# A selective scan between two matmul stages: matmuls, gathers, a softplus and a store change places

### Which function is being tuned?

```python
# x = x + conv(ln_c(x)); then tokens t = t + ffn(ln_t(t))
xz = silu(einsum('oc,bchw->bohw', in_proj_w, x) + in_proj_b)
x_ssm, res, gate = split(xz, 3, axis=1)
xf = silu(conv1d(x_ssm, dw_w, taps=3) + dw_b)
x_h = gather_last(xf per head, perm)               # perm: argsort of a score per token, one per head
dbc = einsum('oc,bcn->bon', dbc_w, xf) + dbc_b
dt = softplus(dbc[:, :, 0]); B_t = dbc[:, :, 1:1+S]; C_t = dbc[:, :, 1+S:]    # all gathered by perm
# scan over 1024 tokens, A = -exp(A_log):
h = exp(dt_t * A) * h + (dt_t * B_t) * x_t ;  y_t = sum_s h * C_t ;  y = y + D * x
y = gather_last(y, argsort(perm)) * silu(gate) + res
conv = silu(einsum('oc,bchw->bohw', out_proj_w, y) + out_proj_b)
# ffn: g = softmax(t @ gate_w + gate_b), values under 0.1 dropped, the rest rescaled to sum 1
out = sum over e of g[:, e] * (t @ expert_w[e] + expert_b[e])
```

### Which lines change?

In the loop over chunks TensorE does the token-time matmuls of the next chunk (`times_of`) ahead of products 1 to 3. GpSimd gathers the rows of chunk 3 ahead of the scan, as it did those of chunks 0 to 2, and computes the softplus of batch 7 in pieces behind the adds of chunks 0, 1 and 2. The rows of batch 7 are stored in chunk 3 and not in chunk 2. The second buffer of scattered rows is zeroed half by VectorE and half by ScalarE ahead of the scan and not by VectorE within chunk 0. In batch 6, GpSimd issues its last scatters of the token order first; the softplus of batch 6 begins ahead of chunk 0's masked times. In chunk 15 the output projection stands behind product 3 and the first y, and the residual two decays earlier. The 8 gathers of the second half of batch 0 (before: 3, 2 and 3 of them in chunks 13 to 15) all come behind chunk 15. In step 0 the normalised tiles, logits and first expert matmuls stand around the last two y, GpSimd adds the second half's residual ahead of 8 gathers, and the gathers of the second half of batch 1 are issued right behind.

```diff
@@ -451,6 +452,8 @@
                 sync.wait_ge(bc_stored.sem, bc_stored.at(c.q, 16))
+                if c.q == 1:
+                    sync.wait_ge(cr_zero[1], 2)
                 part_waits(sync)
@@ -485,7 +488,7 @@
                 if b == NB - 1:
-                    sync.wait_ge(cr_zero, 1)
+                    sync.wait_ge(cr_zero[0], 1)
                     sync.wait_ge(kbd_zero, 3)
@@ -502,14 +505,12 @@
                 if q + 1 < CHUNKS:
-                    if q == 0:
-                        sync.wait_ge(cr_zero, 3)
-                    else:
+                    if q:
                         sync.wait_ge(bc_full[1].sem, bc_full[1].at(q - 1, 3))
...
                     store_y(Chunk(q - 1))
-                if q == 2:
+                if q == 3:
                     store_rows(NB - 1)
@@ -604,18 +605,25 @@
-            def softplus_back(b):
+            def softplus_series(b):
...
                 own.settle()
-                for k in range(TERMS - 2, 0, -1):
+                return own
+
+            def softplus_terms(own, hi, lo):
+
+                for k in range(hi, lo, -1):
                     own.did(pool.tensor_tensor(sp[:, 4, :], sp[:, 4, :], sp[:, 3, :], ALU.mult))
...
                     own.settle()
+
+            def softplus_sum(own):
+
                 own.did(pool.tensor_tensor(sp[:, 4, :], sp[:, 4, :], sp[:, 3, :], ALU.mult))
@@ -623,6 +631,9 @@
                 own.end()
+
+            def steps_and_rows(b):
+
                 half = TPH * HEADS
@@ -634,6 +645,12 @@
+            def softplus_back(b):
+                own = softplus_series(b)
+                softplus_terms(own, TERMS - 2, 0)
+                softplus_sum(own)
+                steps_and_rows(b)
+
             def low_experts(j):
@@ -650,11 +667,11 @@
             def batch(b):
+                if b == NB - 2:
+                    scatter_order(1, 1)
                 if b:
...
                 deviations(b + 1)
-                if b == NB - 2:
-                    scatter_order(1, 1)
                 if b:
@@ -691,13 +708,15 @@
             gather_rows(Chunk(1))
+            softplus_front(NB - 2)
             up_to_token(Chunk(0))
-            softplus_front(NB - 2)
             softplus_back(NB - 2)
...
             gather_rows(Chunk(2))
+            gather_rows(Chunk(3))
+            last_series = softplus_series(NB - 1)
@@ -733,30 +752,31 @@
-            SECOND_Y = {CHUNKS - 3: ((5, 0), (5, 1), (6, 0)), CHUNKS - 2: ((6, 1), (7, 0)), CHUNKS - 1: ((7, 1), (4, 0), (4, 1))}
-
             def body(q):
...
                     add_state(c, s)
-                if q == 0:
-                    softplus_back(NB - 1)
-                if q + 3 < CHUNKS:
+                if q and q + 3 < CHUNKS:
                     if q + 3 == NT:
                         rows_of_all_stored(pool, NB)
-                    if q:
-                        for h in range(HEADS):
-                            pool.wait_ge(y2_full[h].sem, y2_full[h].at(q - 1, 1))
+                    for h in range(HEADS):
+                        pool.wait_ge(y2_full[h].sem, y2_full[h].at(q - 1, 1))
                     gather_rows(Chunk(q + 3))
+                if q == 0:
+                    softplus_terms(last_series, TERMS - 2, 3)
+                if q == 1:
+                    softplus_terms(last_series, 3, 0)
+                if q == 2:
+                    softplus_sum(last_series)
+                    steps_and_rows(NB - 1)
                 if NT < q <= NT + TPH:
                     gather_first(0, [(q - NT - 1, h) for h in range(HEADS)])
-                if q in SECOND_Y:
-                    if q == CHUNKS - 1:
-                        for h in range(HEADS):
-                            pool.wait_ge(y2_full[h].sem, y2_full[h].at(q - 2, 1))
-                    gather_first(1, SECOND_Y[q])
+                if q == CHUNKS - 1:
+                    for h in range(HEADS):
+                        pool.wait_ge(y2_full[h].sem, y2_full[h].at(q - 2, 1))
+                    gather_first(1, [(t, h) for t in range(TPH, NT) for h in range(HEADS)])
@@ -785,11 +805,14 @@
+            z_of(0, 1)
             for k in range(KC):
...
             gather(1, 0)
+            gather(1, 1)
             for b in range(NB - 2):
-                front3(b, 1, True)
+                if b:
+                    front3(b, 1, True)
                 if b + 2 == GB:
@@ -918,6 +941,12 @@
                 silu_of(b, 5)
+                if not ahead:
+                    act.wait_ge(kbd_zero, 1)
+                    for hf in range(2):
+                        act.wait_ge(mm_full[hf].sem, mm_full[hf].at(NB, 0))
+                    act.activation(cr[1][:, S // 2:S, :], bc(kbd[:, 0:GB, :].rearrange("p t n -> p (t n)"), 1, S // 2),
+                                   ACT.Copy).then_inc(cr_zero[1], 1)
                 gate_silu(b, 1)
@@ -1046,10 +1075,10 @@
                 deviation3(0)
-                for h in range(HEADS):
-                    y_rows(last, h)
                 x3_high(0, 0, FRONT_BANKS)
+                y_rows(last, 0)
                 gate_exp(0, 0)
+                y_rows(last, 1)
@@ -1283,18 +1312,16 @@
                     rows_of(Chunk(q + 1))
-                products(c, 1, 3)
-                if q + 1 < CHUNKS:
                     times_of(Chunk(q + 1))
-                if q == CHUNKS - 1:
-                    out_proj(0, FRONT_BANKS)
-                products(c, 3, 4)
+                products(c, 1, 4)
                 if q == CHUNKS - 2:
...
                     rows_by_tokens(NB - 1, 0, 1)
+                if q == CHUNKS - 1:
+                    out_proj(0, FRONT_BANKS)
                 products(c, 4, 6)
@@ -1445,16 +1472,16 @@
             t_by_tokens(0, FRONT_BANKS)
-            for i in range(2):
-                y_of(Chunk(CHUNKS - 1), i)
             normalised_by_channels(0, xn0, FRONT_BANKS)
+            y_of(Chunk(CHUNKS - 1), 0)
             logits(0, 0)
             pe.wait_ge(wexp_low, WEXP_PARTS)
+            experts(0, 0, 0, 1)
+            logits_by_tokens(0)
+            y_of(Chunk(CHUNKS - 1), 1)
+            experts(0, 0, 1, 2)
             for h in range(HEADS):
                 pe.wait_ge(y2_used[h].sem, y2_used[h].at(CHUNKS, 0))
-            experts(0, 0, 0, 1)
-            logits_by_tokens(0)
-            experts(0, 0, 1, 2)
             y_by_channels(0, 1)
@@ -1689,7 +1716,8 @@
                     dve.wait_ge(mm_full[hf].sem, mm_full[hf].at(b, 0))
-                dve.memset(cr[i].bitcast(F32), 0.0).then_inc(cr_zero, 1)
+                part = cr[0][:, :, :] if i == 0 else cr[1][:, 0:S // 2, :]
+                dve.memset(part.bitcast(F32), 0.0).then_inc(cr_zero[i], 1)
@@ -1822,15 +1850,14 @@
                     whole_kernel(Chunk(q - 1))
-                if q == CHUNKS - 1:
-                    low_z(0)
                 if q + 1 < CHUNKS:
...
                     distances(Chunk(q + 1))
-                if q == 0:
-                    zero_rows(1, NB)
-                for s in range(1, 4):
-                    times_decay(c, s)
+                times_decay(c, 1)
+                times_decay(c, 2)
+                if q == CHUNKS - 1:
+                    low_z(0)
+                times_decay(c, 3)
                 if q + 1 < CHUNKS:
@@ -1842,10 +1869,10 @@
                     exponents(Chunk(q + 2))
+                if q == CHUNKS - 1:
+                    residual(0, 0)
                 times_decay(c, 6)
                 times_decay(c, 7)
-                if q == CHUNKS - 1:
-                    residual(0, 0)
                 if q + 1 < CHUNKS:
@@ -2039,9 +2066,10 @@
             flatten(second)
+            zero_rows(1, NB)
             exponents(second)
-            dve.memset(hs[0][0:SUB, :], 0.0).then_inc(cr_zero, 1)
-            dve.wait_ge(cr_zero, 2)
+            dve.memset(hs[0][0:SUB, :], 0.0).then_inc(h_zero, 1)
+            dve.wait_ge(h_zero, 1)
             next_states(first)
@@ -2052,8 +2080,8 @@
             statistics3(front, 0, 0)
+            normalise(front, 0, 0, xn0)
             whole_kernel(Chunk(CHUNKS - 1))
-            normalise(front, 0, 0, xn0)
             dve.wait_ge(k_ready.sem, k_ready.at(CHUNKS, 0))
```

More of the change, by code:

```diff
@@ L316, in metaformer @@
         y_stored = [signal(f"y_stored{i}", 16) for i in range(2)]
-        cr_zero = sem("cr_zero")
+        cr_zero = [sem(f"cr_zero{i}") for i in range(2)]
+        h_zero = sem("h_zero")
         kbd_zero = sem("kbd_zero")
```

### What did one profiled run look like?

The page is one execution under the profiler, slowest core; times in us unless marked ns, Lnnn a source line. Parts: engine busy times, 40 slices in busy tenths (PEclk is TensorE's granted clock), DMA queues, the critical chain, the costliest instruction groups (busy, mean ns, idle before and its releaser), DMA issues.

```text
span 1040.2 us, 15638 instructions
## 1 busy us (share of the span) xinstructions
PE 924.8 (89%) x4658; PEld 717.2 (69%) x4658; DVE 751.8 (72%) x2003; ACT 534.3 (51%) x1036; POOL 484.1 (47%) x549
## 2 busy tenths in 40 slices
PE   4998999998766877676679999999999999999997
PEld 3887888876444554444467778777787777877776
DVE  5678778552766777675558778787787877878875
ACT  2787777766787888775423333333333333333330
POOL 2166578757677777887371323413234232340000
PEclk8999999987687888887889999999999999999999
DMA  5235675476263434543340131401314013140001
GB/s 165 97 102 177 184 189 169 129 174 173 69 149 117 131 106 133 158 128 96 129 163 24 43 136 40 162 25 46 131 40 161 25 47 130 41 161 20 20 1 41
DMA packets 63689, 110.07 MB, mean 106 GB/s; under 512 B 18538, under 2 KB 44436, under 8 KB 60564
## 3 DMA queue, kind: packets, MB, share of 16 engines
q1 hardware_dynamic: 54388, 90.23, 27.3%
q0 software_dynamic: 7168, 18.03, 6.5%
q10 hardware_dynamic: 2080, 1.19, 0.7%
HBM read 61.51 MB, written 47.92 MB: 105 GB/s over the span
## 4 chain that ended last, share of the span: by engine, by line
PE 62%; POOL 16%; DVE 6%; DMA 5%; issue 5%; ACT 3%; SPq 1%; ACTq 0%; POOLq 0%; DVEq 0%
PE bank L1405 34%; POOL sm L713 10%; PE bank L1137 6%; PE bank L1341 5%; PE bank L1314 4%; PE bank L1369 2%; PE bank L1147 2%; PE bank L1265 2%; DMA score_scratch<-score 1%; PE bank L1353 1%; DMA bc_scratch<-r 1%; DVE kbd L1816 1%; PE bank L1197 1%; DMA xin<-rows_scratch,turn 1%; DMA bl<-bc_scratch 1%
## 5 line engine op out<-in xcount | busy, mean ns | idle before, releaser
L781 POOL TENSOR_TENSOR ssm<-ssm,rg 128x512 f32<-128x512 f32 x30 | 35.1, 1193 | 257.3 <-DVE ssm L1875 257.3
L769 POOL DMA_INDIRECT xtm<-y_scratch,idxu x112 | 111.0, 991 | 76.3 <-DVE idxu L1867 45.4
L1405 PE MATMUL bank<-wexph,xhl 128*128 128x512 f32 x512 | 144.1, 403 | 0.5 <-DVE xf L1981 0.5
L713 POOL TENSOR_TENSOR sm<-sm,rg 128x512 f32<-128x512 f32 x96 | 122.6, 1277 | 46.4 <-DVE rg L1801 34.5
L1405 PE MATMUL bank<-wexph,cr 128*128 128x512 f32 x512 | 143.2, 401 | 0.0
L1405 PEld LDWEIGHTS bank<-wexph,xhl 128*128 128x128 f32 x512 | 93.2, 188 | 23.1 <-DVE xf L1981 2.3
L1405 PEld LDWEIGHTS bank<-wexph,cr 128*128 128x128 f32 x512 | 93.4, 188 | 21.9 <-DVE ysb L1981 1.7
L1801 DVE TENSOR_TENSOR rg<-rg,bank 128x512 f32<-128x512 f32 x112 | 72.4, 680 | 28.6 <-PE bank L1265 18.0
L946 ACT ACTIVATE rg<-dists,aown 128x512 f32<-128x512 f32 x128 | 81.7, 720 | 0.0
L1405 PE MATMUL bank<-wexpl,xhl 128*128 128x512 f32 x256 | 80.7, 396 | 0.0
L1405 PE MATMUL bank<-wexpl,cr 128*128 128x512 f32 x256 | 80.4, 395 | 0.0
(11 more groups left out here) (308 smaller groups left out, 2094.7 us busy)
## 6 DMA issues: line engine op xcount, KB each, us to landing
xin<-in_x SPq DMA_DIRECT2D x16, 1024.0 KB, 5.3
res_gate_scratch<-rg SPq DMA_DIRECT2D x16, 1024.0 KB, 10.6
rg<-res_gate_scratch SPq DMA_DIRECT2D x8, 2048.0 KB
y_scratch<-ysb SPq DMA_DIRECT2D x16, 512.0 KB, 2.9
out<-stage SPq DMA_DIRECT2D x16, 512.0 KB, 2.8
rows_scratch<-stage SPq DMA_DIRECT2D x8, 580.0 KB, 7.0
bc_scratch<-r SPq DMA_DIRECT2D x16, 288.0 KB, 4.2
rows_scratch<-xr SPq DMA_DIRECT2D x6, 580.0 KB, 8.6
```

The source lines that it names most:

```text
L713: pool.tensor_tensor(total, bc(dskip[:, :], 1, ST) if s == 0 else total, new, ALU.add).then_inc(summed.sem, 1)
L769: pool.indirect_dma_start(out=xtm[:, t, h * P:(h + 1) * P], out_offset=None, in_=y_d[b // GB].rearrange("q p s c -> (q p s) c"), in_offset ...
L1405: last = pe.matmul(bank[4 + i][:, :], x_[:, k, i * P:(i + 1) * P], w[:, 2 * ep * KC + k:2 * ep * KC + k + KC + 1:KC, :], start=(n + k == 0 ...
```

### How fast was the old version?

| | before |
|---|---|
| median of 3 runs (lowest to highest) | 1039.38 us (1036.49 to 1044.58) |
| profiled execution: own time, span | 1042.02 us, 1040.2 us |
| mean granted TensorE clock | 0.927 |
| PE busy | 924.8 us (89%) |
| DVE busy | 751.8 us (72%) |
| ACT busy | 534.3 us (51%) |
| POOL busy | 484.1 us (47%) |
| chain that ended last: PE, POOL, DVE, DMA | 62%, 16%, 6%, 5% |
| first product of chunk 0 / last add of chunk 15 / end | 254.83 / 501.3 / 1040.2 us |

### What was predicted before the run?

The whole kernel was taken as bound by TensorE, the scan by a loop over engines and, late, by GpSimd. Terms summed to 23 us, less some contention: 19 to 20 us faster, 1020 us, range 1008 to 1031.

### Did it help?

New time over old: 0.968, so faster.

| | before | after |
|---|---|---|
| median of 4 runs each (lowest to highest) | 1041.17 us (1036.49 to 1044.58) | 1006.34 us (1004.7 to 1010.08) |
| ratio after to before, 95% interval | | 0.968 (0.9651 to 0.9708) |
| profiled execution: span | 1040.2 us | 1008.3 us |
| mean granted TensorE clock | 0.927 | 0.937 |

The kernel became 33 us faster by the ratio, 34.8 us by the medians. On a second chip the same pair gave 0.9651 (0.9628 to 0.9674). The forecast was 19 to 20 us, with a range that ended at 1008 us: right in sign, much too small. The profiled execution after, with its span of 1008.3 us, is the slowest of its four.

What follows compares the result with a forecast made beforehand.

Steps and rivals of the forecast that it cites:

- The middle of the scan: Seven chunks: GpSimd's 2.70 us wait goes, but row store and reload hold a chunk near 13.9 us; gain about 5 us.
- the 3.6 us for what follows it: Middle of the scan: product, copies and subtractions ahead of the next store, added to 10.3 us of storing and reloading rows.
- the chunks with four gathers on GpSimd: In the scan: chunks with four gathers on GpSimd were to stay at 14.65 us.
- The start of the scan: 3.47 us memset leaves the path, GpSimd's softplus and gathers between chunks 0 and 1 mostly go; net about 4 us.
- a copy on ScalarE: Start of the scan: half of the memset becomes this copy, delaying the first decays by some 2.2 us.
- The end of the scan: Gathers after chunk 13 go, and the out projection no longer precedes product 3 (VectorE waited 4.18 us); about 6 us.
- the order of step 0: Step 0: normalised tiles and logits no longer wait for the last y; about 3 us.
- The add ahead of the gathers: Step 0, second half's add, formerly behind eight gathers: TensorE's 6.00 us wait shrinks to under 1; about 5 us.
- Contention: Shared transfer queues and the tighter hand-over, with eight late gathers (10 us), take back some of 23 us, leaving 19 to 20.
- The strongest way to a slower kernel: Scan: stores and early gathers crowd transfers, each chunk's rows land 1 to 2 us later; 1045 us; slower given 0.03.

### Why the direction was right and the size wrong

The main cause, with 12 to 15 of the 33 to 37 us, is one reordering on TensorE. The matmuls that give the next chunk's token times went ahead of products 1 to 3 of this chunk. VectorE works in order, and its distances, which need these matmuls, stand ahead of its products with the decays; so GpSimd, which adds those up, had waited in each chunk, mostly 2.5 to 2.7 us and 21.3 us over eight chunks. This edit alone, on the kernel before, brought 13.3 us (1036.39 to 1023.05 us); taken out of the changed kernel it cost 12.4 to 15.4 us. The rest has four parts, each measured by putting it back: the end of the scan with the order of step 0's first half 8.7 us, the start of the scan 6.2 us, the residual add ahead of eight gathers, with the next eight gathers right behind it, 5.5 to 8.5 us, and four scatters in batch 6 2.3 us. The intervals of the ratios leave each of these about 3 us either way, so for the scatters zero is possible. Together 35 to 41 us; the whole measured 33 us on one chip and 37 us on another.

Step by step, against the forecast:

1. *The middle of the scan gains 5 us, since transfers hold a chunk near 13.9 us.* This is the step that failed, by size. The mechanism was right: after the change 69.4% of the chain in that stretch is the store, issue and reload of the rows, and with half of the loads left out the kernel took 5.6 to 8.6 us less. But the term was mis-sized. The way from the store of the rows to the first product was taken as 10.3 us from a single row. That row was a contended one: its store took 4.49 us, right behind GpSimd's gathers. Once the chunk is shorter, four of the eight stores fall clear of the gathers and take 3.0 to 3.2 us. Leaving out the chunk that the store of batch 7's rows stalls, the way is 8.75 to 10.08 us with a mean of 9.3; the 3.6 us for what follows it, as forecast, come on top. So these seven chunks took 12.2 to 13.8 us with a mean of 12.9 (106.46 less 16.18 us, by 7), not 13.9: they gained 11.3 us together where 5 had been forecast. The stalled one lost 0.4 us, which leaves 10.9 us. A pass of 9.2 us, from 277.68 to 286.89, was in the trace of before as well.

2. *The same edit outside chunks 1 to 9* had no term in the sum; the forecast said that the chunks with four gathers on GpSimd stay as they are. Chunks 10 to 12 do, at 14.6 us. But on the kernel before, the moved matmuls gave 1.5 us in chunk 9 and 1.0 us in chunk 13 as well.

3. *The start of the scan gains 4 us.* It gained 6.2 us, as measured by putting the start back. The forecast took off 2.2 us for a copy on ScalarE that it saw on the path of the first decays. Counted from the deviations of batch 7, the decays do start 3.1 us later with the copy (47.0 against 43.9 us). But the first product waits for its reloaded rows until 47.1 and 47.3 us, and GpSimd's first add, which needs both, starts only 0.5 us later (49.5 against 49.0 us), behind the gathers of chunk 3 that the change put ahead of it.

4. *Batch 6 was left out.* The forecast priced nothing ahead of 254 us, though the change moves 5 us of scatters there from behind the norm of batch 7 into GpSimd's idle time. GpSimd can work on the gathered rows 6.2 us sooner, TensorE's wait for them (2.10 to 2.74 us in three kernels with the old order) is gone, and by the traces about 2 us is all that it can be worth, since after that TensorE's own work ends last. The measured 2.3 us has zero within its interval.

5. *The end of the scan gains 6 us and the order of step 0 gains 3 us.* 8.7 us together: right. Most of it lies late: with this part alone put back, the traces have 1.4 us up to the kernel-matrix add of chunk 14 and 5.6 us from there to the logits.

6. *The add ahead of the gathers gains 5 us.* The mechanism held: TensorE's wait was 6.00 us with the old order, 5.05 us when it was put back, and nothing after the change. The price was low by the clock: the four matmuls behind that wait, in a stretch with a mean granted clock of 0.71, took 2.07 us instead of 1.13 us, and the next step took 33.9 instead of 32.3 us. So 5.2 us came from the stretch with the wait and about 1.6 us from the step behind it, where the lower clock is.

7. *Contention takes back 3 to 4 of the 23 us.* No such loss shows. The stores of the rows got faster on the whole, since the shorter chunk moved the stores away from the gathers. The late gathers did no harm either: TensorE reaches the second half's transposes, at 496.27 us, with no wait recorded.

The strongest way to a slower kernel, crowded transfers that delay each chunk's rows by 1 to 2 us, did not happen outside the one chunk behind the store of batch 7's rows, whose own store took 6.71 us (6.41 us before).

### What carries over to other kernels?

A chain through in-order engines is often held by what merely stands in the way: look, for each wait of the bottleneck engine, at which instruction of its feeder is late and what that instruction's own feeder did first. When a change exposes a new bound, size it by the spread of its rows, the contended and the free ones, because the change also moves what they collide with. And price every hunk of a diff, the ones ahead of the interesting stage as well.

### What did the runs show of the hardware?

In the middle of the scan, in one trace of the kernel before and two of the changed one, the same 288 KB store of rows took 3.0 to 3.2 us when it was issued 0.5 us or more behind GpSimd's two indirect gathers, and 3.6 to 4.6 us when it was closer. Where a store of 1.16 MB had gone out ahead of the gathers as well, it took 5.9 to 6.7 us. SyncE issues the stores and GpSimd the gathers. The Trainium skill states in "DMA: Bandwidth & Descriptors", section "Issuing engines are not separate DMA queues", that transfers started by SyncE, ScalarE or GpSimd run on the same 16 DMA engines and interleave; the trace agrees, as a store issued by SyncE lands later behind gathers issued by GpSimd.

A wait of 6.00 us on TensorE cost more than its own length: the granted clock was 0.71 in the 6 us behind it, and the step that followed took 33.9 us where the next took 32.4 us. TensorE worked for about 3.4 us at the level of 0.50, which by estimate costs half of that, 1.7 us. No run changed the clock alone, so that it is the whole of the 1.5 us is read from the traces.
